# One tile of source rows in every sixth group copied row by row by SyncE instead of gathered by GpSimd, in a GNN layer

## The diff under test

In the second of the two edge loops (groups 56 to 187, 22 turns of six groups), GpSimd gathers only 7 of the 8 tiles of the sixth group of each turn. The eighth tile is brought into a buffer of its own, `own`, by SyncE: 128 transfers of one row (256 bytes) each, whose address in x comes from a register. The row numbers of all 22 tiles are brought into the SBUF once (`own_src`), and SyncE loads 8 of them at a time into registers. The transfers are spread over the turn: 24 behind each of the first five attribute loads and 8 behind the sixth. VectorE waits for `s_own` before it takes the statistics of that tile, and subtracts its mean in an instruction of its own, which gives `own` free. GpSimd's and VectorE's loops are unrolled to one turn.

```diff
--- before.py
+++ after.py
@@ -60,6 +60,12 @@
     SLOW = 64
     assert E % SLOW == 0
 
+    TURN = 6
+    R0 = PARTS // 2 + 2
+    TURNS = (GROUPS // 2 - 2 - R0) // (TURN // 2)
+    LATE = R0 + TURNS * (TURN // 2)
+    REGS = 8
+
     REALC = -(-E // CHUNK)
     TAILC = REALC - FULL * CPG
     TABK = -(-CBLK // 2)
@@ -96,6 +102,8 @@
         base_row = sb("base_row", [1, CHUNKS], i32)
         rows = sb("rows", [P, 2, 2, TILES, H])
         raw = sb("raw", [P, 2, TILES, H])
+        own = sb("own", [P, H])
+        own_src = sb("own_src", [1, TURNS, CHUNK], i32)
         idx = sb("idx", [P, 2, TILES], i32)
         xT = sb("xT", [P, GROUP])
         h0 = sb("h0", [P, NODES])
@@ -171,6 +179,7 @@
         s_flag = sem("s_flag")
         s_free = [sem("s_free0"), sem("s_free1")]
         s_gath = [sem("s_gath0"), sem("s_gath1")]
+        s_own, s_ownfree, s_ownix = sem("s_own"), sem("s_ownfree"), sem("s_ownix")
         s_norm = sem("s_norm")
         s_attr = [sem("s_attr0"), sem("s_attr1")]
         s_tra, s_trb = sem("s_tra"), sem("s_trb")
@@ -306,10 +315,33 @@
             sp.wait_ge(s_zero, 2)
             sp.dma_start(xn[0:LASTP, (NBLK - 1) * HALF:NBLK * HALF, :].rearrange("p t d -> p (t d)"),
                          node_tail(x)).then_inc(s_x, 16)
-            with sp.Fori(4, GROUPS - 2, 2) as g:
+            e0 = (2 * R0 + TURN - 1) * GROUP + (CPG - 1) * CHUNK
+            sp.dma_start(own_src[0:1, :, :], src[e0:e0 + TURNS * TURN * GROUP].rearrange(
+                "(o m e) -> o m e", o=1, e=TURN * GROUP)[:, :, 0:CHUNK]).then_inc(s_ownix, 16)
+            own_regs = [sp.alloc_register(f"own_row{c}") for c in range(REGS)]
+
+            def load_own(m, p0, p1):
+
+                for p in range(p0, p1):
+                    c = p % REGS
+                    if c == 0:
+                        sp.reg_load(own_regs, own_src[0:1, bass.ds(m, 1), 2 * p + 1:2 * p + 2 * REGS:2])
+                        own_rows = [sp.snap(r, min_val=0, max_val=N - 1) for r in own_regs]
+                    sp.dma_start(own[p:p + 1, :], x[bass.ds(own_rows[c], 1), :]).then_inc(s_own, 16)
+
+            with sp.Fori(4, 2 * R0, 2) as g:
                 load_attr(g, 0)
                 load_attr(g + 1, 1)
-            load_attr(GROUPS - 2, 0)
+            sp.wait_ge(s_ownix, 16)
+            EACH = -(-P // (TURN * REGS)) * REGS
+            with sp.Fori(0, TURNS) as m:
+                for q in range(TURN):
+                    load_attr(m * TURN + 2 * R0 + q, q % 2)
+                    if q == 0:
+                        sp.wait_ge(s_ownfree, m + 1)
+                    load_own(m, min(P, q * EACH), min(P, (q + 1) * EACH))
+            for g in range(2 * LATE, GROUPS - 1):
+                load_attr(g, g % 2)
             g = GROUPS - 1
             sp.wait_ge(s_trb, g - 1)
             for c in range(TAILC):
@@ -380,12 +412,23 @@
             for k in range(2):
                 pool.wait_ge(s_ix[k], 16)
                 gather(k, TILES)
-            with pool.Fori(1, GROUPS // 2 - 1) as v:
+            def gather_pair(v, held):
                 for k in range(2):
 
                     pool.wait_ge(s_ix[k], 16)
                     pool.wait_ge(s_free[k], v)
-                    gather(k, TILES)
+                    gather(k, TILES - 1 if held and k == 1 else TILES)
+
+            with pool.Fori(1, R0) as v:
+                gather_pair(v, False)
+            pair = pool.alloc_register("pair")
+            pool.reg_mov(pair, R0 - 1)
+            with pool.Fori(0, TURNS) as m:
+                for r in range(TURN // 2):
+                    pool.reg_add(pair, pair, 1)
+                    gather_pair(pool.snap(pair, min_val=1, max_val=GROUPS // 2), r == TURN // 2 - 1)
+            for v in range(LATE, GROUPS // 2 - 1):
+                gather_pair(v, False)
 
             pool.wait_ge(s_flag, 1)
             f = pool.value_load(flag[0:1, 0:1], min_val=0, max_val=P)
@@ -545,6 +588,7 @@
             dve.memset(base_row[:, :], 0).then_inc(s_zero, 1)
 
             dve.memset(xn[:, (NBLK - 1) * HALF:NBE * HALF, :], 0.0).then_inc(s_zero, 1)
+            dve.memset(own[:, :], 0.0).then_inc(s_ownfree, 1)
 
             dve.memset(node_in[0:H, 0:ZSPLIT], 0.0)
             dve.memset(wno[:, :], 0.0)
@@ -589,7 +633,7 @@
 
             base_regs = [dve.alloc_register(f"window_base{c}") for c in range(CPG)]
 
-            def edge_iter(i, k, gathered, stage, mid, agg, nodes):
+            def edge_iter(i, k, gathered, stage, mid, agg, nodes, owned=None):
 
 
                 j = 1 - k
@@ -614,8 +658,11 @@
                 base = i * 8 + 8
                 if gathered is not None:
                     dve.wait_ge(s_gath[j], gathered)
-                    for q in range(raws):
+                    for q in range(raws if owned is None else raws - 1):
                         last = nc.vector.bn_stats(bn[:, RAW_T + q, :], raw[:, j, q, :])
+                    if owned is not None:
+                        dve.wait_ge(s_own, owned)
+                        last = nc.vector.bn_stats(bn[:, RAW_T + TILES - 1, :], own[:, :])
                 if nodes is not None:
                     xb = xn[:, bass.ds(nodes * NPT, NPT), :]
                     for q in range(NPT):
@@ -652,9 +699,13 @@
                     dve.wait_ge(s_st, base + 3)
                     var_step(P, lo, hi).then_inc(s_var, 1)
                 if gathered is not None:
-                    nc.vector.tensor_tensor(rows[:, j, 0, 0:raws, :], raw[:, j, 0:raws, :],
-                                            st[:, 1, RAW_T:RAW_T + raws].unsqueeze(2).to_broadcast([P, raws, H]),
+                    led = raws if owned is None else raws - 1
+                    nc.vector.tensor_tensor(rows[:, j, 0, 0:led, :], raw[:, j, 0:led, :],
+                                            st[:, 1, RAW_T:RAW_T + led].unsqueeze(2).to_broadcast([P, led, H]),
                                             ALU.subtract).then_inc(s_free[j], 1)
+                    if owned is not None:
+                        nc.vector.tensor_scalar(rows[:, j, 0, TILES - 1, :], own[:, :], st[:, 1, ALLT - TILES - 1:ALLT - TILES],
+                                                None, ALU.subtract).then_inc(s_ownfree, 1)
                 if nodes is not None:
                     nc.vector.tensor_tensor(hs[:, k, :, :], xb, st[:, 1, NODE_T:RAW_T].unsqueeze(2)
                                             .to_broadcast([P, NPT, H]), ALU.subtract)
@@ -721,15 +772,23 @@
             with dve.Fori(2, PARTS // 2 + 2) as n:
                 edge_iter(n * 2, 0, n * GV + GV, True, True, 2, n * 2 - 4)
                 edge_iter(n * 2 + 1, 1, n * GV + 2 * GV, True, True, 2, n * 2 - 3)
-            with dve.Fori(PARTS // 2 + 2, GROUPS // 2 - 2) as n:
-                edge_iter(n * 2, 0, n * GV + GV, True, True, 2, None)
+            with dve.Fori(0, TURNS) as m:
+                for r in range(TURN // 2):
+                    h = r == TURN // 2 - 1
+                    i = m * TURN + 2 * (R0 + r)
+                    edge_iter(i, 0, m * (GV * TURN // 2 - 16) + ((R0 + r + 1) * GV - (16 if h else 0)), True, True, 2, None,
+                              m * (16 * P) + 16 * P if h else None)
+                    edge_iter(i + 1, 1, m * (GV * TURN // 2) + (R0 + r + 2) * GV, True, True, 2, None)
+            HELD = 16 * TURNS
+            for n in range(LATE, GROUPS // 2 - 2):
+                edge_iter(n * 2, 0, n * GV + GV - HELD, True, True, 2, None)
                 edge_iter(n * 2 + 1, 1, n * GV + 2 * GV, True, True, 2, None)
             n = GROUPS // 2
             dve.wait_ge(s_flag, 1)
             f = dve.value_load(flag[0:1, 0:1], min_val=0, max_val=P)
-            edge_iter(GROUPS - 4, 0, (n - 1) * GV, True, True, 2, None)
+            edge_iter(GROUPS - 4, 0, (n - 1) * GV - HELD, True, True, 2, None)
             edge_iter(GROUPS - 3, 1, n * GV, False, True, 2, None)
-            edge_iter(GROUPS - 2, 0, (n - 1) * GV + 32 * TAILC, False, True, 2, None)
+            edge_iter(GROUPS - 2, 0, (n - 1) * GV - HELD + 32 * TAILC, False, True, 2, None)
             edge_iter(GROUPS - 1, 1, None, False, True, 2, None)
             edge_iter(GROUPS, 0, None, False, True, 2, None)
             edge_iter(GROUPS + 1, 1, None, False, False, 2, None)
```

## The computation

```python
h = jnp.maximum(_layernorm(x, axis=-1), 0.0)            # (12500, 64)
row, col = (edge_index[0], edge_index[1])               # src, dst: 200000 each
msg = jnp.concatenate([h[row], edge_attr], axis=1)      # the gather: 200000 rows of 64 values
msg = _mlp(msg, ...)                                    # 3 relu layers, layernorm, output layer
agg = jax.ops.segment_sum(msg, col, num_segments=12500)
out = x + h + _mlp(jnp.concatenate([h, agg, u[batch0]], axis=1), ...)
```

## The kernel as it stood

| what | us |
|---|---|
| time, median of 3 runs (lowest, highest) | 2185.0 (2183.26, 2185.27) |
| span of the profiled execution | 2170.2 |
| TensorE matmul busy | 1633.8 (75%) |
| GpSimd busy | 1569.5 (72%) |
| VectorE busy | 1315.9 (61%) |
| ScalarE busy | 1184.9 (55%) |
| GpSimd, the 1564 gathers of line 376 | 1534.7 busy, 499.9 idle before them |
| VectorE, line 618, waiting for gathered rows | 758.2 in 193 waits |
| mean DMA traffic | 51 GB/s |

### Its profile

How to read it: one execution, slowest core, us unless ns; L and a number is a source line. 1 busy time by engine, 2 the same in 40 slices (tenths; PEclk the granted TensorE clock), 3 DMA queues, 4 the chain that set the end, 5 groups by cost and what they waited for, 6 DMA issues and landing times.

```text
span 2170.2 us, 34525 instructions
## 1 busy us (share of the span) xinstructions
PE 1633.8 (75%) x7556; PEld 910.8 (42%) x7556; DVE 1315.9 (61%) x7403; ACT 1184.9 (55%) x2873; POOL 1569.5 (72%) x1607
## 2 busy tenths in 40 slices
PE   5777877767777778677776787787777877777587
PEld 3344444434443344344443444444434444443244
DVE  6666666666656555565565555655655556556745
ACT  4556666556565555555555555555555555555443
POOL 7777777777777777777777777777777777777702
PEclk8988888898889888988889888888888888889789
DMA  5211111121112221222222212222222122222001
GB/s 146 55 49 49 50 48 52 48 52 50 49 50 52 52 50 50 52 52 50 50 50 54 50 50 50 54 50 49 50 54 50 50 51 53 50 50 54 22 17 43
DMA packets 163365, 111.39 MB, mean 51 GB/s; under 512 B 30384, under 2 KB 138196, under 8 KB 163348
## 3 DMA queue, kind: packets, MB, share of 16 engines
q0 software_dynamic: 50048, 51.35, 11.2%
q1 hardware_dynamic: 113156, 59.23, 9.4%
q10 hardware_dynamic: 144, 0.63, 0.1%
HBM read 107.89 MB, written 3.20 MB: 51 GB/s over the span
## 4 chain that ended last, share of the span: by engine, by line
POOL 29%; DVE 29%; DMA 19%; issue 17%; PE 4%; ACT 1%; POOLq 0%; SPq 0%; DVEq 0%; ACTq 0%
POOL raw L376 29%; DMA raw<-in_x_dram,idx 18%; DVE bn L628 8%; DVE bn L618 8%; DVE rows L655 5%; DVE st L642 1%; DVE idx L649 1%; DVE st L240 1%; DVE st L643 1%; DVE onehot L635 1%; PE l L955 1%; PE l L962 1%; DVE st L646 1%; PE l L967 1%; PE tb L978 1%
## 5 line engine op out<-in xcount | busy, mean ns | idle before, releaser
L376 POOL DMA_INDIRECT raw<-in_x_dram,idx x1564 | 1534.7, 981 | 499.9 <-issue 446.6
L618 DVE BATCH_NORM_STATS2 bn<-raw 128x6 f32<-128x64 f32 x1564 | 217.3, 212 | 759.1 <-DMA raw<-in_x_dram,idx 758.2
L859 PE MATMUL l<-h,w 128*128 128x512 f32 x392 | 296.4, 847 | 452.7 <-ACT h L474 451.8
L244 ACT ACTIVATE st<-st,eps 128x18 f32<-128x18 f32 (+2 forms) x211 | 65.1, 308 | 496.1 <-DVE st L240 493.3
L859 PEld LDWEIGHTS l<-h,w 128*128 128x128 f32 x392 | 68.7, 220 | 613.9 <-ACT h L474 612.2
L443 ACT ACTIVATE h<-l,w 128x512 f32<-128x512 f32 x196 | 134.5, 686 | 314.0 <-PE l L859 314.0
L874 PE MATMUL l<-xT,w 128*128 128x512 f32 x392 | 271.5, 782 | 0.0
L885 PE MATMUL agg<-onehot,cen 128*64 128x64 f32 x3128 | 224.5, 225 | 23.5 <-ACT cen L452 22.1
L452 ACT ACTIVATE cen<-t2b,shift,rstd 128x63 f32<-128x63 f32 x780 | 239.8, 422 | 2.7 <-DVE shift L684 2.7
L452 ACT ACTIVATE cen<-t2a,shift,rstd 128x63 f32<-128x63 f32 x784 | 241.1, 422 | 0.0
L885 PEld LDWEIGHTS agg<-onehot,cen 128*64 128x64 f32 x3128 | 197.4, 138 | 61.7 <-ACT cen L452 44.1
(11 more groups left out here) (145 smaller groups left out, 2054.8 us busy)
## 6 DMA issues: line engine op xcount, KB each, us to landing
rows<-in_edge_attr_dram SPq DMA_DIRECT2D x195, 256.0 KB, 2.9
raw<-in_x_dram,idx POOLq DMA_INDIRECT x1564
xn<-in_x_dram SPq DMA_DIRECT2D x6, 512.0 KB
out_dram<-res SPq DMA_DIRECT2D x12, 256.0 KB, 2.1
nat<-in_src_dram SPq DMA_DIRECT2D x1, 768.0 KB
nat<-in_dst_dram SPq DMA_DIRECT2D x1, 768.0 KB
w<-in_weights_dram ACTq DMA_DIRECT2D x1, 614.0 KB, 4.2
rows<-in_edge_attr_dram SPq DMA_DIRECT2D x1, 64.0 KB
```

What stands on the lines that cost most here:

```text
L376: pool.indirect_dma_start(out=raw[:, k, j, :], out_offset=None, in_=x, in_offset=bass.IndirectOffsetOnAxis(ap=idx[:, k, j:j + 1], axis=0)) ...
L618: last = nc.vector.bn_stats(bn[:, RAW_T + q, :], raw[:, j, q, :])
L859: pe.matmul(ps_l2[:, 0:m], wl2[:, :], h1[:, 0:m], start=True, stop=True).then_inc(s_l2, 1)
```

## Timing with the edit

Change in run time: +34.0%.

| | us |
|---|---|
| before, median of 4 | 2185.03 (2183.26 to 2185.27) |
| after, median of 4 | 2925.93 (2925.58 to 2927.77) |
| ratio, 95% interval | 1.3396 (1.3377 to 1.3415) |
| span of the profiled execution after | 2924.1 |

A forecast was written before the change was run, and what follows sets the result against it. GpSimd looked like the limit, but a loop of latencies through gathers, landing and VectorE's subtraction was taken to set the period. The sum was 2185 - 2 (saved) + 10 (packets) = 2193 us, range 2155 to 2222.

The forecast's parts named there:

- the price of a row in SyncE's queue: SyncE, second edge loop: transfer 0.24 us plus about 0.1 us register work; 24 rows take 8.2 of 10.27 us.
- its strongest other side: Held groups: GpSimd's long stand empties its run-ahead, gather count sets the loop, 27 us gained, 2158 us; faster 0.29.
- the packets' traffic: Row transfers' packets share engines with the gathers: landings growing by 0.08 us cost 10.6 us over 132 groups.
- The step on the gathers: Edge loop: one gather per group is stretched about 0.3 us by GpSimd's buffer wait, taken about five gathers ahead.
- a loop of latencies: Edge-loop period is 3.74, 2.36 and 4.1 us, without gather count; one gather less saves only about 2 us.

## Looking back

### Why the prediction was wrong: the bill of the engine that takes over

The forecast was 2193 us, a small loss; measured were 2925.9 us against 2185.0 us, a loss of 741 us.

**The main cause: SyncE can't issue the rows in the time of a turn.** The change gives SyncE 128 row transfers for each turn of six groups, some 62 us long. A row takes 0.42 us of its queue, and each eight rows need a register load of 1.82 us, with its address and check 2.1 us: 16 rounds of 5.5 us are 88 us. With six attribute loads (3.5 us), pauses of the queue (3.8 us, most of it behind the branch at the turn's end) and the wait for the tile's buffer (0.8 us) it comes to some 96 us, and 96.9 us was the length of a turn in the kernel after. SyncE's queue was 55% of the chain of waits. Three runs of the changed kernel take the new work apart. With the register loads taken out of the loop, and every transfer kept (each then copies one of the same eight rows), it took 2153.7 us. With the transfers and VectorE's wait for them taken out, and the register loads kept, it took 2149.3 us in its single execution; without both, 2150.0 us. So neither the small transfers nor the register loads in themselves do harm: the sum of the issue times does. Nor did the different rows of the changed kernel land late: the last one of a turn, issued at 1460.6 us, had landed 1.2 us later. The two runs that keep one half also load less code (17 and 19 packets of instructions against 146), but the pauses that go with it make 84 of the 741 us at most.

**The step that failed: the price of a row in SyncE's queue.** The prediction put it at 0.34 us, from a small transfer of 0.24 us and "about 0.1 us for the register work", and concluded that 24 rows take 8.2 us of a group's 10.27 us. Measured are 0.69 us a row, twice the term; 24 rows and an attribute load took 17.1 us and more. The transfer was right, 0.23 us, and with the row numbers loaded once and never changed a row took 0.32 us, close to the term. What it left out is the work that a new address asks for: 0.28 us a row for the load of the row numbers, plain in the diff as one for each eight rows, with its address and check, and about 0.1 us a row for computing each address. The trace of the kernel before has register loads, which the prediction does not use: one register on SyncE in 0.48 us, and four on VectorE in 0.34 us, 196 times.

```profile
L322 SPq TENSOR_LOAD <-flag x1: 482/482/482, 2025.2 to 2025.2; - x1
L601 DVEq TENSOR_LOAD <-base_row x196: 339/343/586, 50.2 to 2077.5; - x196
```

They would have put the term into the sum, but too low: why eight registers took 1.82 us isn't shown. A slower case was due for a term whose nearest row was that far off. The range ended at 2222 us, and its strongest other side was a gain. That the kernel became slower, as was forecast, is luck: the forecast loss came from the packets' traffic, the measured one from the issue.

**What the late queue delays.** SyncE issues in order, so the rows delay its other work too. In the kernel after TensorE waited 740.3 us for the edges' own values, which queue behind the copied rows, and VectorE 333.6 us for the copied tile itself. With the same copies spread over ten groups the kernel took 2227.0 us against 2190.9 us: the copied tile was never waited for, but a turn lasted 108 us where ten groups take 103 (some 94 us of issue, 8.6 us of waiting for the tile's buffer, 3.4 to 3.9 us of pause at the branch). The attribute loads came every 11.7 to 12.0 us during eight of the ten groups, and TensorE waited for them.

**The step on the gathers failed too.** The prediction read the stretch of one gather per group, whose follower starts 0.1 us after VectorE's subtraction, as GpSimd's wait for that subtraction, taken five gathers ahead; it built a loop of latencies on it and concluded that a gather less saves nothing. With the 22 tiles left out and no copies the kernel took 2150.0 us against 2190.9 us, 41 us less, and a group with seven gathers took 9.07 us where those with eight took 10.32 us: all of a gather's time is saved. The traces show what the 0.1 us is. A gather is stretched when it starts while VectorE runs one of two other operations of 128x512 values, the one-hot table of destinations or the scaling of the rows: this was so for all 912 stretched gathers from 60 us on in the traces of the kernel before and of the four experiments that were not slower, and no gather that started so kept the beat. The kernel before has it ahead of the gather that the prediction took its reading from, which started at 2026.59 us:

```profile
2026.13 0.67 DVE L635 TENSOR_TENSOR onehot<-iota,dst_tab 128x512 f32<-128x512 f32 x1
```

The subtraction only follows the one-hot table at a fixed distance. Where VectorE was later by some 0.5 us, in 15 groups of the run with the registers loaded once, the fifth gather started 0.7 to 0.9 us before the subtraction's end, unstretched, and another gather was stretched instead. And where GpSimd truly waited for the subtraction, 67 times in the kernel after, it stood ahead of the first gather of a group, as the program has it, and not five gathers early; it went on 0.76 to 0.89 us after the subtraction's end and not 0.1 us. One of these waits:

```profile
1464.25 0.62 DVE L703 TENSOR_TENSOR rows<-raw,st 128x448 f32<-128x448 f32 x1
1465.64 0.94 POOL L408 DMA_INDIRECT raw<-in_x_dram,idx  x1 [21.46 <-DVE rows L703]
```

So GpSimd's own issue sets the period, 1.25 us a gather and one stretch of some 0.3 us. Why a gather that starts beside these two operations takes longer isn't shown. The Trainium skill, "Perfetto Trace Analysis", section "GPSIMD Engine Instruction", advises to time GpSimd by the spacing of starts and not by the durations; the 9.07 us of a group with seven gathers are such a spacing, where the duration of its stretched gather (1.33 us in one that was looked at) is the same as in its neighbour with eight gathers.

**What was right:** that the transfers' packets cost little. With all of them issued in time the kernel took 3.7 us more than without any, though they read the same eight rows over and over; the prediction had 10.6 us, from a growth of the landings that no row gave.

**Where 41 us came from.** 22 groups with seven gathers, each shorter by 1.25 us, are 27 us. Another 13 us go with nine idle times of GpSimd of 1.9 to 2.1 us, which come every 14 groups before and not at all in the turns: such a group took 11.75 us instead of 10.30. Unrolling GpSimd's loop alone kept them (2187.9 us against 2188.8 us); why they vanish otherwise stays open.

### What to carry to other kernels

When work goes from a busy engine to an idle one, write the bill of the idle one for every instruction of the new path (register loads, address work, the transfer, the waits), each with its nearest row in the trace, against the time that it has, and hold it against the lead of its other work, not only against the mean. Data-dependent addresses are dear in number: here each row cost 0.69 us of SyncE, so one gathered tile of 1.25 us on GpSimd became 88 us on SyncE. An idle time that ends when another engine finishes is no proof of a wait: look for a place in the trace where the other is late, and ask what else that engine was doing when the slow instruction began.

### What the runs showed of the hardware

- A load of eight registers from the SBUF held SyncE's queue for 1.82 us, eight times the 0.23 us of the transfer instruction that uses one of them. A load of one held it for 0.48 us, a load of four on VectorE took 0.34 us.
- 128 one-row transfers in about 61 us, 22 times, beside the gathers and the attribute loads, lengthened the whole kernel by 3.7 us only (all from the same eight rows of x).
- A gather on GpSimd took 0.1 to 0.8 us longer exactly when it started while VectorE ran the one-hot table or the scaling of the rows (128x512 values each): 912 of 912 in five traces.
- SyncE paused 2.4 to 2.7 us behind the branch of its loop in the kernel that fetched 146 packets of instructions; with 19 packets, the registers loaded once, there was no such pause.
- GpSimd's gathers idled for about 2 us once in 14 groups (112 gathers), with the loop rolled or unrolled; in the changed kernels, with a gather fewer in every sixth group and VectorE's loop unrolled too, it was not seen there.
